# Two cross-attention blocks: loads in another order, and GpSimd's large memsets behind the operand splits

**Profile.** The page is one execution under the profiler, slowest core; times in us unless marked ns, Lnnn a source line. Parts: engine busy times, 40 slices in busy tenths (PEclk is TensorE's granted clock), DMA queues, the critical chain, the costliest instruction groups (busy, mean ns, idle before and its releaser), DMA issues.

```text
span 122.6 us, 2270 instructions; the slowest of 8 cores (119.0 to 122.6 us)
## 1 busy us (share of the span) xinstructions
PE 107.0 (87%) x816; PEld 80.7 (66%) x816; DVE 93.4 (76%) x180; ACT 83.5 (68%) x282; POOL 66.1 (54%) x71
## 2 busy tenths in 40 slices
PE   7616999807699978999999999999999999999991
PEld 7513778705586845999879876748576667676750
DVE  0797933749994297898999899999997679698621
ACT  4001044690787698999975999999899488867510
POOL 7999600265674532153324209999279828593300
PEclk9985599965555599999999999999999999999999
DMA  3999999700000000009466000000000001000001
GB/s 100 149 212 236 224 247 368 268 16 0 3 8 0 0 0 3 19 5 228 114 151 191 0 0 8 3 0 0 5 0 0 0 0 43 5 0 0 0 0 43
DMA packets 5578, 8.11 MB, mean 66 GB/s; under 512 B 432, under 2 KB 3760, under 8 KB 5568
## 3 DMA queue, kind: packets, MB, share of 16 engines
q1 hardware_dynamic: 5568, 7.98, 25.5%
HBM read 5.56 MB, written 0.26 MB: 47 GB/s over the span
## 4 chain that ended last, share of the span: by engine, by line
PE 41%; ACT 23%; DMA 11%; DVE 9%; SPq 9%; POOL 3%; issue 2%
PE bank L607 26%; PE bank L817 12%; DMA probs<-in_w 11%; ACT T L1173 5%; ACT probs L1194 4%; DVE T L1015 3%; PE bank L682 3%; ACT probsT L1135 2%; SPq L555 2%; POOL probs L1231 2%; DVE w2p L881 1%; ACT probs L1103 1%; SPq L568 1%; SPq L571 1%; ACT probs L1085 1%
## 5 line engine op out<-in xcount | busy, mean ns | idle before, releaser
L1278 POOL TENSOR_TENSOR probs<-probs,rs 128x512 f32<-128x512 f32 x30 | 30.5, 1043 | 13.4 <-DVE rs L1041 13.1
L1194 ACT ACTIVATE probs<-bank,nm 128x256 f32<-128x256 f32 x64 | 29.8, 525 | 1.9 <-DVE nm L1031 1.9
L1031 DVE TENSOR_REDUCE nm<-bank 128x2 f32<-128x512 f32 x32 | 20.5, 681 | 1.4 <-PE bank L607 1.4
L817 PEld LDWEIGHTS bank<-small,probs 128*128 128x128 f32 x128 | 14.0, 140 | 6.7 <-issue 3.1
L817 PE MATMUL bank<-small,probs 128*128 128x128 f32 x128 | 18.1, 280 | 0.1
L1194 ACT ACTIVATION_READ_ACCUMULATOR probs<-bank,nm 128x1 f32 x64 | 16.4, 257 | 0.0
L1053 DVE COPY probsT<-bank 128x512 f32<-128x512 f32 x19 | 12.9, 680 | 4.4 <-PE bank L817 4.3
L607 PE MATMUL bank<-T,XA 128*128 128x512 f32 x32 | 13.7, 428 | 0.3 <-ACT probs L1194 0.2
L1231 POOL TENSOR_TENSOR probs<-probs,rs 128x512 f32<-128x512 f32 x8 | 9.5, 1194 | 7.9 <-DVE rs L904 7.9
L1085 ACT ACTIVATE probs<-bank,nm 128x128 f32<-128x128 f32 x32 | 11.3, 387 | 2.5 <-DVE nm L898 2.4
L607 PE MATMUL bank<-T,XB 128*128 128x512 f32 x32 | 12.6, 394 | 0.0
(11 more groups left out here) (122 smaller groups left out, 219.0 us busy)
## 6 DMA issues: line engine op xcount, KB each, us to landing
T<-T SPq DMA_DIRECT2D x8, 256.0 KB, 3.9
w<-in_w SPq DMA_DIRECT2D x1, 1024.0 KB, 10.5
probs<-in_w SPq DMA_DIRECT2D x1, 1024.0 KB, 14.0
early<-in_hT SPq DMA_DIRECT2D x2, 256.0 KB, 5.7
early<-in_kvw SPq DMA_DIRECT2D x2, 256.0 KB, 8.9
Vp_first<-in_ctx SPq DMA_DIRECT2D x2, 256.0 KB, 8.1
probsT<-in_l SPq DMA_DIRECT2D x1, 384.0 KB, 10.5
small<-in_sm SPq DMA_DIRECT2D x1, 320.0 KB, 11.7
```

The lines of the kernel that those rows point to most:

```text
L817: t = e.transpose(pb[:, a:a + 128], probs[:, ring(i, qh), j, kh * 128:(kh + 1) * 128], sm("ident"))
L1031: e.tensor_reduce(nm1[:, ring(i, qh), :], bank[place["S", i, qh]][:, :].rearrange("p (h t) -> p h t", h=2), AX.X, ALU.max, negate=True).th ...
L1194: t = e.activation(probs[:, k, j, :], bank[place["S", i, qh]][:, j * 256:(j + 1) * 256], ACT.Exp, bias=nm1[:, k, j:j + 1], scale=1.0, accu ...
L1278: e.tensor_tensor(probs[:, k, :, :], probs[:, k, :, :], rs1[:, k, :].unsqueeze(2).to_broadcast([128, 2, 256]), ALU.mult).then_inc(pool_ste ...
```

**Old kernel.**

| what | value |
|---|---|
| time, median of 3 runs | 124.68 us (124.28 to 124.96) |
| profiled execution, span of its slowest core | 122.6 us (cores 119.0 to 122.6) |
| PE busy | 107.0 us, 87% |
| DVE busy | 93.4 us, 76% |
| ACT busy | 83.5 us, 68% |
| POOL busy | 66.1 us, 54% |
| bytes read from HBM | 5.56 MB |

**Computes.**

```python
# block 0: 16 heads of width 16; keys and values from concat(ctx, x), queries from x (the latents)
h = concat([ctx, x], 1)                        # per batch entry 128 tokens x 256
q = x @ q_w + q_b ; kv = h @ kv_w + kv_b       # kv holds k and v interleaved
attn = softmax(where(mask, q @ k.T / 16, -inf)) @ v
y = rmsnorm(attn @ out_w + out_b + x) * postnorm_w
x1 = gelu(y @ mlp_w1 + b1) @ mlp_w2 + b2 + x
# block 1: 8 heads of width 64 over channels; x1 normalised over both axes
xn = (x1 - mean) * rsqrt(var + eps) * gamma + beta
out = x1 + Wo @ softmax((Wq xn).T (Wk ctx) / 8) @ (Wv ctx).T + bo
```

**Change tried.** The loads are issued in another order, which the planner also sees. GpSimd's four large memsets now wait until the key weight has landed and until those of the splits `hTl` 0, `hTl` 1 and `wkl` are done that the plan has not put on GpSimd itself.

```diff
 LOADS = dict(
-    h0=2048, sm=640, wo=2048, wq=2048, h1=2048, wk=2048, l1=4 * L1W, msk=1024, wv=2048, x=2048, ctx=4096,
+    h0=2048, h1=2048, wk=2048, sm=640, wq=2048, l1=4 * L1W, msk=1024, wv=2048, wo=2048, x=2048, ctx=4096,
     w1=8192, sm2=2900, w2=8192, dup=4096, rows=1024,
 )
@@ in the program of GpSimd
             e.wait_ge(pool_init, 1)
 
 
+            w.wait_ge(loads["wk"], 16)
+            for step in (("hTl", 0), ("hTl", 1), ("wkl",)):
+                if runs[step] != "POOL":
+                    w.wait_ge(*done(*step))
             for odd in range(2):
                 own(e.memset(f(XB[half(1 - odd), odd, :, :, :]), 0.0))
                 own(e.memset(f(T2[half(1 - odd), odd, :, :, :, :]), 0.0))
```

**Estimate beforehand.** The prediction took the closing matrix products as fixed, entered by way of w2's landing near 26 us. W2 0 and early products +0.3, mostly absorbed, with some chance of 1 to 2 us relief, gave 124.5 us, range 122.4 to 126.8.

**After the run.** Change in run time: +8.4%.

The changed kernel takes 134.83 us (median of 4 runs, 134.1 to 135.17) against 124.81 us before (124.28 to 124.96), a ratio of 1.084 with a 95% interval of 1.080 to 1.089: 10 us slower. The spans of its cores are 129.0 to 132.8 us, and no core escapes.

A forecast was written before the change was run, and what follows sets the result against it.

The forecast's parts named there:

- the split keys at 9.5 instead of 13.3: Early path: with the key weight loaded at 8.0 us, its split would be done at 9.5 us instead of 13.3.
- shift a little, either way: Later engine orders, since the load order also feeds the planner: a small shift in either direction, with no time given.
- They still end before GpSimd's next work: GpSimd's moved memsets, two of 3.5 us and two of 1 us at 9.6 to 19 us, end before its next work.
- W2 0: Last big load, w2, whose split opens the first softmax's second half: lands at 26 us again, so no change.
- The hold-up of VectorE: Moved memsets beside VectorE's mask, query copies and value split: up to 2 us of delay, mostly absorbed by the w2 wait.
- strongest way to slower: Held-up value split and mask push the first row maxima beyond 24 us, delaying w2's split: 126.5 us; slower at 0.36.
- The sum of early products: Key products 4.0 us and query products 4.1 us after 9.5 us: end at 17.6 us against 17.3, +0.3, mostly absorbed.
- the 3.27 us: VectorE before the change: a 0.69 us subtraction said to take 3.27 us, until the memset beside it ended.

**Why the prediction was wrong.**

**Main cause of the measured outcome.** The kernel became 10 us slower because the plan, fed with the new load order, moved the subtraction that makes the low part of the key weight from VectorE to GpSimd, and there it stood behind 13.3 us of memsets that the other half of the change had just moved to 11.3 us. The key products waited for it until 26.07 us; they had started at 13.32. With the loads in the new order but the memsets left at the start of the program, the same subtraction stood behind memsets that ended at 14.4 us, the key products started at 16.19 us, and the kernel took 126.38 us. So it took both halves of the change to lose 10 us. With this one subtraction put ahead of the memsets, and all else as changed, the kernel took 124.63 us instead of 134.83, 1.002 of the kernel before. Put between the memsets, behind 9.3 us of them and ahead of 3.95 us, it took 130.84 us.

**The step that failed: "the split keys at 9.5 instead of 13.3".** The prediction took the load times and added the splits as if they stayed on the engines of the trace before. The loads came roughly as estimated: the key weight was there at 9.31 us (estimate 8.0), the query weight at 11.04 (estimate 11). The high part of the key weight was done at 9.74 us. Only its low part was missing, until 25.93 us, as it had changed engines. The change itself had the hint: its wait leaves out splits that the plan runs on GpSimd, and the table of engines allows GpSimd for this one. A wait of GpSimd for its own later step would never end, so such a guard is written where that placement can happen. The prediction did say that engine orders "shift a little, either way", and gave that no price.

**"They still end before GpSimd's next work" failed with it.** That was read from the row of the addition at 23.7 us, the next work in the old order. In the new order the next work was the key weight's split, wanted at 9.7 us. The prediction also counted only the four large memsets, some 9 us, and left out the four on one partition, another 4 us (4.12 in the trace before), and it had them start at 9.6 us instead of 11.3. Even in the old order the step is wrong: with the memsets' wait alone, and the old load order, the memsets ended at 28.1 us, the additions and the first normalisation followed, the latter 4.7 us late, and the kernel took 126.94 us, 1.021 of before.

**"W2 0" held as a landing, but not as a gate.** W2 landed at 26.3 us before and at 25.1 after. Before, the split of w2 waited for its landing at 26.3 us. After, it waited for VectorE's row maxima and started at 36.8 us. The slack behind that gate was about 2.3 us, so it could absorb an early delay of that size, and 10.5 of 12.8 us went through.

**The hold-up of VectorE was real, and a bystander.** The prediction's strongest way to slower was memsets that hold VectorE's mask and value split up, at 126.5 us. With the key split ahead of the memsets the mask cast still took 2.12 us beside a memset, and the kernel was as fast as before. With the memsets' wait alone the mask cast took 2.81 us on the slowest core and the row maxima began at 23.97 us instead of 21.91, and on that core the split of w2 still waited for its landing. The way to slower was GpSimd's queue.

**The sum of early products.** The prediction expected key and query products behind each other to end near 17.6 us. With the key split put ahead of the memsets, the last key products ended at 18.1 us, half a microsecond later, but partly by luck: the products began at 10.56 us, with the query's, and not at 9.5, and the query products took 3.1 us and not 4.1, as their second pair ran at the upper clock level (granted 1.00). There the new load order gave nothing: the split of w2 again waited for its landing. A kernel with the new load order, the key split on VectorE and the memsets at the start was not run.

The Trainium skill, PSUM — Partial Sum Buffer, section "Engine vs sequencer instructions", says that the queues of ScalarE, VectorE and GpSimd are strict FIFO. The trace agrees: a subtraction whose inputs were ready at 9.74 us started at 24.67, right behind the last memset.

**What to carry to other kernels.**

Where a planner chooses engines, a change to its input is a change to the program: before costing a diff by the old trace, ask which steps may change engine, and what stands ahead of them there, above all work that the planner does not know. A filler such as a memset is free only while nothing on the path shares its queue; moving it later is safe only behind the first urgent step of that engine, and only if it still ends before the next one. If a wait skips a step because the step runs on the same engine, that step itself has just been put behind what follows the wait.

**What the runs showed of the hardware.**

VectorE is held up by GpSimd's memsets in some operations and not in others. In the changed kernel, 12 to 21 us:

```profile
14.06 1.89 DVE L851 TENSOR_SCALAR mrow<-probs 128x256 bf16<-128x256 int32 x1
15.88 1.25 DVE L877 CAST LB<-early 128x512 fp32r<-128x512 f32 x1
17.15 0.69 DVE L881 TENSOR_TENSOR LB<-early,LB 128x512 fp32r<-128x512 f32 x1
```

In the kernel before, first the mask cast with no memset beside it, from the timeline, then the two small scalings ahead of the first subtraction (least, median and greatest duration in ns, first and last start in us):

```profile
15.04 0.29 DVE L851 TENSOR_SCALAR mrow<-probs 128x256 bf16<-128x256 int32 x1
```

```profile
L858 DVE TENSOR_SCALAR qbs<-qs,small x2: 3403/3467/3531, 6.7 to 6.9; 128x2 f32<-128x2 f32 x2
```

The mask cast of the changed kernel ends at 15.95 us, just after the memset that started at 12.29 had ended at 15.80; with no memset beside it, in the kernel before, it took 0.29 us. The weight's cast takes 1.25 us beside the next memset and 0.43 us alone. But the subtraction takes its 0.69 us in the middle of a memset of 3.67 us. So the 3.27 us that the prediction read as a subtraction held up by a memset were something else: it stood behind two small scalings of 3.40 and 3.53 us, which were themselves held up.

The Trainium skill, SBUF — State Buffer, section "Who interferes with whom", says that VectorE's copies, casts and `tensor_scalar` can take the port pair that it shares with GpSimd, exclusively for a whole instruction, and that a VectorE operation with two SBUF inputs contends only with a GpSimd instruction that reads SBUF. These rows agree: cast and scaling wait for a memset's end, and the subtraction runs through beside a memset, which only writes. The other half of the rule shows too: with the new load order alone, VectorE's subtraction for the value weight ran beside GpSimd's subtraction, which reads SBUF, and took 1.67 us instead of 0.69. Beside GpSimd's additions the first cast of w2 took 1.70 us instead of 0.69.
